# A four-layer perceiver kernel: layer 1's expert products re-ordered over column tiles, and layer 3's chunk loop written out

### What is the reference?

```python
# layer 1, feed-forward: T=128 rows, E=32 experts, cap=5 rows each, G=16 adapters
probs = softmax(gelu([x, stats(x)] @ r1_w.T + r1_b) @ r2_w.T)
topp, topi = top_k(probs, 2)
idx = ...                                  # the best 5 routed rows of each expert
up = einsum('eci,eji->ecj', x[idx], w_up)  # w_up 32 x 1024 x 256
gate, upv = split(up, 2, axis=-1)
hact = silu(gate) * upv
ye = einsum('ecj,eoj->eco', hact, w_down)  # w_down 32 x 256 x 512
out = zeros((T, 256)).at[idx].add(w * ye)
# 16 adapters on all rows: a_up 256 x 256, a_down 256 x 128 each
ag, av = split(einsum('tc,gjc->tgj', x, a_up), 2, axis=-1)
out = out + einsum('tg,tgo->to', gw, einsum('tgj,goj->tgo', silu(ag) * av, a_down))

# layer 3, cross attention: 16 heads of 64
q, k, v = heads(x @ Wq), heads(context @ Wk), heads(context @ Wv)
out = softmax(q @ k.T * 64 ** -0.5) @ v @ Wo
```

### Which lines change?

It gives the experts of layer 1 these parts: the buffers and first eight loads are moved into a block of their own ahead of the layer's small attention; up products run with the expert innermost (for each half and each k, four matmuls into four column tiles), as do the down products; two pairs of banks alternate, and the next group's up products are placed between the parts of this group's work; the vector work is re-ordered to match. In layer 3's cross attention the loop body becomes 12 chunks (48 steps), run once, and the last two chunks stay behind it.

```diff
+AHEAD_EXPERTS = 8
@@ wide_attention
-    BODY = 2 * groups
+    CHUNKS = NCH - 2
+    BODY, TAIL = CHUNKS * groups, 2 * groups
-    LOOPS = NCH // 2
+    LOOPS = (NCH - 2) * groups // BODY
...
-            with pe.Fori(0, LOOPS - 1) as i:
+            with pe.Fori(0, LOOPS) as i:
                 for st in range(BODY):
                     slots(i, st, True, True)
-            for st in range(BODY):
-                slots(LOOPS - 1, st, st + 1 < BODY, st + 2 < BODY)
+            for st in range(TAIL):
+                slots(LOOPS, st, st + 1 < TAIL, st + 2 < TAIL)
@@ new, called by program() behind layer 1's cross attention
+def first_experts(core):
+
+    nc, held = core.nc, ExitStack()
+    up = held.enter_context(nc.sbuf_tensor("experts_up", [P, AHEAD_EXPERTS, DT, 1024], F32, side="right"))
+    down = held.enter_context(nc.sbuf_tensor("experts_down", [P, AHEAD_EXPERTS, 4, D], F32, side="right"))
...
+        def _(sp):
+            for e in range(AHEAD_EXPERTS):
+                sp.dma_start(up[:, e], core.dram["w_up"][e]).then_inc(up_in[e], 16)
+                sp.dma_start(down[:, e], core.dram["w_down"][e]).then_inc(down_in[e], 16)
@@ l1_ffn, sync
-            for e in range(E):
-                if e >= RING:
-                    sp.wait_ge(up_used, e - RING + 1)
-                sp.dma_start(up[:, e % RING], core.dram["w_up"][e]).then_inc(up_in[e % RING], 16)
-                if e >= RING:
-                    sp.wait_ge(down_used, e - RING + 1)
-                sp.dma_start(down[:, e % RING], core.dram["w_down"][e]).then_inc(down_in[e % RING], 16)
+            ups(2)
+            for q in range(3, GROUPS):
+                ups(q)
+                downs(q - 1)
+            downs(GROUPS - 1)
@@ l1_ffn, vector
             for q in range(GROUPS):
...
+                nc.vector.tensor_tensor(hact[:], sg[:], ps[:, bank + 1, :], ALU.mult).then_inc(hact_ready, 1)
+                adaptive_gate(2 * q)
                 dve.wait_ge(hactT_in_psum, q + 1)
                 nc.vector.tensor_copy(hactT[:].rearrange("p k n -> p (k n)"), ps[:, 2, :]).then_inc(hactT_ready, 1)
+                adaptive_sum(2 * q)
+                adaptive_gate(2 * q + 1)
+                adaptive_sum(2 * q + 1)
                 dve.wait_ge(down_used, PER * (q + 1))
                 nc.vector.tensor_copy(ye[:, q], ps[:, 3, 0:D]).then_inc(ye_ready, 1)
@@ l1_ffn, tensor
+            def up_products(q, n):
+                bank = up_bank(q)
+                if n == 0:
+                    for e in range(q * PER, (q + 1) * PER):
+                        pe.wait_ge(up_in[e % UPS], 16 * (e // UPS + 1))
+                    if q > 1:
+                        pe.wait_ge(hact_ready, q - 1)
+                for k in range(DT):
+                    for j in range(PER):
+                        e = q * PER + j
+                        last = nc.tensor.matmul(ps[j * SLOTS:(j + 1) * SLOTS, bank + n, :],
+                                                xeT[:, k, e * SLOTS:(e + 1) * SLOTS],
+                                                up[:, e % UPS, k, n * INTER:(n + 1) * INTER],
+                                                start=(k == 0), stop=(k == DT - 1))
+                        if n == 1 and k == DT - 1:
+                            last.then_inc(up_used, 1)
...
+            for n in range(2):
+                up_products(0, n)
             for q in range(GROUPS):
-                for j in range(PER):
-                    e = q * PER + j
-                    pe.wait_ge(up_in[e % RING], 16 * (e // RING + 1))
...
-                    for n in range(2):
-                        for k in range(DT):
-                            last = nc.tensor.matmul(ps[j * SLOTS:(j + 1) * SLOTS, n, :],
...
+                more = q + 1 < GROUPS
+                adaptive_in(2 * q)
+                if more:
+                    up_products(q + 1, 0)
                 pe.wait_ge(hact_ready, q + 1)
...
                 transposed(nc, ps, 2, hact, INTER // P, ident, hactT_in_psum)
+                adaptive_out(2 * q)
+                adaptive_in(2 * q + 1)
+                if more:
+                    up_products(q + 1, 1)
+                adaptive_out(2 * q + 1)
                 pe.wait_ge(hactT_ready, q + 1)
                 if q:
                     pe.wait_ge(ye_ready, q)
-                for j in range(PER):
...
+                down_products(q)
```

More of the change, by code:

```diff
@@ L875, in lower @@
             def lower(i, c, k):
-                pool.wait_ge(hi_ready, i * (4 * DT) + (2 * (DT * c + k) + 2))
+                pool.wait_ge(hi_ready, i * (CHUNKS * 2 * DT) + (2 * (DT * c + k) + 2))
                 nc.gpsimd.tensor_tensor(clo[:, c % 2, k], ctxb[:, k], chi[:, c % 2, k].bitcast(F32),
@@ L930, in _, with body @@
             step_max(0, 0)
-            def body(i, more):
-                for st in range(BODY):
-                    if st + 1 < BODY or more:
+            def body(i, steps, more):
+                for st in range(steps):
+                    if st + 1 < steps or more:
                         if st % groups == groups - 1 and more:
@@ L938, in body @@
                         step_max(i, st + 1)
-            with pool.Fori(0, LOOPS - 1) as i:
-                body(i, True)
-            body(LOOPS - 1, False)
+            with pool.Fori(0, LOOPS) as i:
+                body(i, BODY, True)
+            body(LOOPS, TAIL, False)
         @block.scalar
@@ L948, in upper @@
                 k, cols = n // 2, slice((n % 2) * BLK, (n % 2 + 1) * BLK)
-                act.wait_ge(ctx_in, i * 32 + 16 * (c + 1))
+                act.wait_ge(ctx_in, i * (CHUNKS * 16) + 16 * (c + 1))
                 if wait:
-                    act.wait_ge(v_in_psum, i * (2 * groups * TPC) + groups * TPC * (c - 1))
+                    act.wait_ge(v_in_psum, i * (CHUNKS * groups * TPC) + groups * TPC * (c - 1))
                 nc.scalar.activation(chi[:, c % 2, k, cols], ctxb[:, k, cols], ACT.Copy).then_inc(hi_ready, 1)
@@ L1022, in _ @@
             slots(0, -1, True, True, False)
-            with act.Fori(0, LOOPS - 1) as i:
+            with act.Fori(0, LOOPS) as i:
                 for st in range(BODY):
                     slots(i, st, True, True, True)
-            for st in range(BODY):
-                slots(LOOPS - 1, st, st + 1 < BODY, st + 2 < BODY, False)
+            for st in range(TAIL):
+                slots(LOOPS, st, st + 1 < TAIL, st + 2 < TAIL, False)
         @block.vector
@@ L1174, in _ @@
             slots(0, -1, True, True)
-            with dve.Fori(0, LOOPS - 1) as i:
+            with dve.Fori(0, LOOPS) as i:
                 for st in range(BODY):
                     slots(i, st, True, True)
-            for st in range(BODY):
-                slots(LOOPS - 1, st, st + 1 < BODY, st + 2 < BODY)
+            for st in range(TAIL):
+                slots(LOOPS, st, st + 1 < TAIL, st + 2 < TAIL)
             dve.wait_ge(acc_free, STEPS + 1)
@@ L1236, in key @@
                 if g == 0 and hb == 0:
-                    pe.wait_ge(lo_ready, i * (2 * DT) + DT * (c + 1))
+                    pe.wait_ge(lo_ready, i * (CHUNKS * DT) + DT * (c + 1))
                 out = free(i, at)
@@ L2078, in cross_weights @@
             core.weight("xbo") if "xbo" in has else None)
+def first_experts(core):
+    nc, held = core.nc, ExitStack()
+    up = held.enter_context(nc.sbuf_tensor("experts_up", [P, AHEAD_EXPERTS, DT, 1024], F32, side="right"))
+    down = held.enter_context(nc.sbuf_tensor("experts_down", [P, AHEAD_EXPERTS, 4, D], F32, side="right"))
+    up_in = [nc.alloc_semaphore(f"up_in{n}") for n in range(AHEAD_EXPERTS)]
+    down_in = [nc.alloc_semaphore(f"down_in{n}") for n in range(AHEAD_EXPERTS)]
+    core.experts = up, down, up_in, down_in
+    with nc.Block() as block:
+        @block.sync
+        def _(sp):
+            for e in range(AHEAD_EXPERTS):
+                sp.dma_start(up[:, e], core.dram["w_up"][e]).then_inc(up_in[e], 16)
+                sp.dma_start(down[:, e], core.dram["w_down"][e]).then_inc(down_in[e], 16)
+    return held
 def l1_ffn(core):
@@ L2092, in l1_ffn, with up_bank @@
     GROUPS = E // PER
-    RING = 8
+    UPS, DOWNS = AHEAD_EXPERTS, AHEAD_EXPERTS
+    def up_bank(q):
+        return 6 * (q % 2)
     with Scope(core, "l1f") as s:
@@ L2113, in l1_ffn @@
         wselT = s.sb("wselT", [P, GROUPS, P])
-        up = s.sb("up", [P, RING, DT, 2 * INTER])
-        down = s.sb("down", [P, RING, INTER // P, D])
+        up, down, up_in, down_in = core.experts
         sg, hact = s.sb("sg", [P, INTER]), s.sb("hact", [P, INTER])
@@ L2129, in l1_ffn @@
             "hactT_ready ye_ready a_in_psum asig_done ah_ready ay_in_psum ay_added out_in_psum")
-        up_in = s.signals(" ".join(f"up_in{n}" for n in range(RING)))
-        down_in = s.signals(" ".join(f"down_in{n}" for n in range(RING)))
         a_in = s.signals("a_in0 a_in1")
@@ L2136, in _, with ups, downs @@
         def _(sp):
-            for e in range(E):
-                if e >= RING:
```

(93 more changed lines are left out.)

### What does the profiler show before the change?

One profiled execution on the slowest core, in us unless ns is written; L12 is line 12 of the kernel. 1 busy time (PEld: TensorE's weight loads), 2 busy tenths in 40 slices (PEclk: granted clock), 3 DMA queues, 4 the chain that ended last, 5 costly groups with the idle time before them and its releaser, 6 DMA issues. The chain is left out here.

```text
span 3237.3 us, 79976 instructions
## 1 busy us (share of the span) xinstructions
PE 2756.2 (85%) x32394; PEld 2149.0 (66%) x32394; DVE 2202.4 (68%) x3880; ACT 1917.4 (59%) x2968; POOL 1215.2 (38%) x1347
## 2 busy tenths in 40 slices
PE   6999999956899999975886754899999999999995
PEld 4777777744677777752435643687878787878874
DVE  6787878845778777754115756577777777777773
ACT  3777777731677777761004711576767676767772
POOL 2777777720677777750103301211111111111110
PEclk7999999976999999996787756899999999999997
DMA  2000000010000000005764520000000000000002
GB/s 112 25 14 24 24 25 24 2 48 23 24 25 24 13 24 24 13 24 210 280 243 147 160 82 23 13 13 14 13 14 13 14 13 14 13 14 13 2 2 85
DMA packets 33144, 153.19 MB, mean 47 GB/s; under 512 B 3328, under 2 KB 3584, under 8 KB 27392
## 3 DMA queue, kind: packets, MB, share of 16 engines
q1 hardware_dynamic: 30720, 141.63, 12.1%
q0 software_dynamic: 2048, 6.29, 0.6%
HBM read 147.78 MB, written 0.13 MB: 46 GB/s over the span
## 5 line engine op out<-in xcount | busy, mean ns | idle before, releaser
L1134 DVE TENSOR_TENSOR l3x_plo<-l3x_p,l3x_phi 128x512 f16<-128x512 f32 x392 | 290.7, 742 | 120.4 <-ACT l3x_phi L995 115.4
L887 POOL TENSOR_TENSOR l3x_negated<-l3x_shift,l3x_maxima 128x4 f32<-128x4 f32 x56 | 33.0, 589 | 714.6 <-DVE l3x_maxima L1120 714.6
L994 ACT ACTIVATE l3x_p<-psum,l3x_unscale 128x512 f32<-128x512 f32 x392 | 269.3, 687 | 42.1 <-PE psum L1289 38.3
L409 ACT ACTIVATE l0x_p<-psum 128x1024 f32<-128x1024 f32 x196 | 201.4, 1027 | 132.4 <-PE psum L667 99.2
L409 ACT ACTIVATE l1x_p<-psum 128x1024 f32<-128x1024 f32 x196 | 201.3, 1027 | 132.2 <-PE psum L667 99.1
L313 POOL TENSOR_TENSOR l1x_plo<-l1x_p,l1x_phi 128x1024 f16<-128x1024 f32 x98 | 221.9, 2265 | 148.1 <-ACT l1x_phi L410 148.0
L313 POOL TENSOR_TENSOR l0x_plo<-l0x_p,l0x_phi 128x1024 f16<-128x1024 f32 x98 | 221.9, 2264 | 147.9 <-ACT l0x_phi L410 147.8
L995 ACT ACTIVATE l3x_phi<-psum,l3x_unscale 128x512 f16<-128x512 f32 x392 | 267.3, 682 | 0.0
L1116 DVE TENSOR_REDUCE l3x_maxima<-psum 128x1 f32<-128x448 f32 x448 | 256.6, 614 | 0.8 <-PE psum L1263 0.7
L505 DVE TENSOR_REDUCE l1x_maxima<-psum 128x1 f32<-128x448 f32 x448 | 248.4, 618 | 12.6 <-DVE l1x_vrest L494 0.9
L505 DVE TENSOR_REDUCE l0x_maxima<-psum 128x1 f32<-128x448 f32 x448 | 248.3, 618 | 12.3 <-DVE l0x_vrest L494 7.5
(11 more groups left out here) (828 smaller groups left out, 9778.7 us busy)
## 6 DMA issues: line engine op xcount, KB each, us to landing
l1f_up<-w_up SPq DMA_DIRECT2D x32, 1024.0 KB, 11.0
l1f_down<-w_down SPq DMA_DIRECT2D x32, 512.0 KB, 9.4
l0x_ctx<-ctxT SPq DMA_DIRECT2D x14, 896.0 KB, 4.6
l1x_ctx<-ctxT SPq DMA_DIRECT2D x14, 896.0 KB, 4.7
l2x_ctx<-ctxT SPq DMA_DIRECT2D x28, 448.0 KB, 4.1
l2x_ctx<-ctx SPq DMA_DIRECT2D x28, 448.0 KB, 3.5
l3x_ctx<-ctxT SPq DMA_DIRECT2D x14, 896.0 KB, 4.7
l3f_w<-mlps SPq DMA_DIRECT2D x3, 2180.0 KB, 8.0
```

The costliest lines, as they stand in the source:

```text
L409: nc.scalar.activation(p32[:, u], src, ACT.Exp)
L994: nc.scalar.activation(shape(p32[:, at % 2]), src, ACT.Exp, scale=unscale[:, g:g + 1])
L1134: nc.vector.tensor_tensor(plo[:, at % 2], p32[:, at % 2], phi[:, at % 2], ALU.subtract).then_inc(plo_ready, 1)
```

### How long did it take before?

| what | value |
|---|---|
| median of 3 runs (lowest to highest) | 3206.68 us (3202.92 to 3233.73) |
| the profiled execution, its own time | 3239.39 us |
| its span in the profile | 3237.3 us |
| mean granted TensorE clock | 0.912 |
| PE busy | 2756.2 us (85%) |
| PEld busy | 2149.0 us (66%) |
| DVE busy | 2202.4 us (68%) |
| ACT busy | 1917.4 us (59%) |
| HBM read | 147.78 MB, 46 GB/s over the span |
| instructions in the span | 79976 |

### What was expected?

Layer 1's expert stage was taken as bound by TensorE's order of work, with transfers close to binding after the change. Sum: 3206.7 - 52 (experts) - 16 (layer 3's loop) = 3139 us, range 3110 to 3170.

### Faster or slower?

Change in run time: -1.3%.

The changed kernel took 3170.2 us (median of 4 runs, 3168.2 to 3173.5), against 3207.2 us before (4 runs); the ratio is 0.9868, with an interval of 0.9827 to 0.9910.

What follows compares the result with a forecast made beforehand.

Steps and rivals of the forecast that it cites:

- loading the first eight experts' weights earlier: Layer 1's expert stage: loading the first eight earlier gives nothing by itself, since they were there when the products began.
- The expert stage was to lose 52 us: Layer 1's expert stage: 135 us against 192 us, 57 us less, of which 52 us were counted.
- 18.3 us, from 391 GB/s: Layer 1's expert stage: a group's 7.2 MB of transfers last 18.3 us at the initial fill's 391 GB/s; six groups charged.
- shorter products: Layer 1's up products: consecutive matmuls in four different column tiles overlap, 4.9 us less per group.
- the next group's products in the waits: Layer 1's expert stage: the next group's up products fill most of the 4.2 us PE waited for ScalarE and VectorE.
- The up products were to fall to 4.0 us a group: Layer 1's up products: from 8.9 us a group to 4.0 us, as 32 weight loads of 124 ns each.
- 15 to 16 us of a group: Layer 1's expert stage: PE alone would need some 15 to 16 us per group, and transfers come close to binding.
- The loop of layer 3 was to lose 16 us: Layer 3's cross attention: straight code removes five loop returns at 2.7 to 4 us, about 16 us.

### Why was the prediction right in its direction and 31 us too low?

The kernel took 3170 us where I had forecast 3139 us: 37 us were saved, not 68. The step that failed is the one on loading the first eight experts' weights earlier. The main cause of the measured time is that the expert stage of layer 1 went from TensorE's pace to that of its weight transfers, which is worth 49 us, and that 24 us of it were given back by the block in which the first eight experts are loaded. The written-out loop of layer 3 adds 12 us.

- *The early loads were taken to give nothing, and to cost nothing.* The prediction has no term for the block in which the first eight experts' weights are now loaded, ahead of the layer's small attention; this is the step that failed. That they give nothing is shown: with the same loads issued at the start of the feed-forward block the stage took 156.3 us instead of 156.5 us. But the kernel as a whole took 3146.4 us then, 23.8 us less than the changed one. The new block has one engine at work, SyncE, and ends for all of them only when its last load is issued; 16 loads (12.6 MB) are more than it issues at once, single issues take up to 4.84 us, and VectorE waited 26.0 us for the next stage where it had waited 3.2 us. I had read the diff for what the loads bring and not for who waits behind them, though the trace before had an issue of 5.4 us in the same burst of loads.
- *The expert stage was to lose 52 us.* It lost about 49, as the remainder of the other two: with the loop of layer 3 put back the changed kernel took 3182.0 us, 24.8 us under the 3206.8 us of before, and the block hides another 23.8 us. The reason, that the stage would go from TensorE's pace nearly to that of the transfers, was right. A group took 24 us with the DMA engines busy for 0.76 of it and takes 17 us at a share of 1.02 and 411 GB/s; the prediction put 18.3 us, from 391 GB/s. With half of each up matrix left out of the loads, and all products kept, the kernel took 16.4 us less. The traces show 71.5 us less for the stage, not 49. Both kept traces of the kernel before are of executions about 28 us longer than its usual ones (3235.0 and 3239.4 us against 3199 to 3212 us), most of it in this stage; four of its 34 other runs are as long, and no run of the changed kernel is. The prediction's sum was taken from such a trace, gave 57 us and was shaded to 52: it came close to 49 partly by luck, because it stayed short of what its own trace was to show.
- *Two means, one floor.* The prediction added two savings: shorter products, by changing the column tile with each matmul, and the next group's products in the waits. With only the order of the matmuls changed, the kernel before went from 3208.3 to 3176.3 us, 32 of the 49 us, and its groups ran at 411 GB/s. The new order also gathers the waits for the four experts' loads ahead of the group, and no run did that alone. With the next group in flight and the experts one after the other again, the changed kernel took 3176.3 us, 6 us more than with the new order, at 409 to 412 GB/s. In that run the up products still changed tile after every four recorded matmuls, and not after eight as in the kernel before, so what the filled waits bring without any change to the products is not shown.
- *The up products were to fall to 4.0 us a group, 32 weight loads of 124 ns, and the down products were given no saving.* TensorE was to need 15 to 16 us of a group and needs 11.4 to 12.0 us. The 124 ns were the length of one weight load and not their spacing (256 of them kept the engine busy for 21.2 us, 83 ns each). Nor were they a limit: a group's 32 down-product weight loads ran in 1.45 us, 45 ns each, beside their matmuls in 1.93 us, where the down products had taken 5.6 us in the mean. The up products took 1.92 us for 16 at a granted clock of 1.00 and 3.64 us at 0.50, 5.1 us a group in the mean; the 120 ns each of the first are near 124 ns only by chance, as the weight loads did not set them. Weight loads for different column tiles overlap as well. The Trainium skill, TensorEngine Tiling (Array Packing), Key Properties, says that different tiles can run weight loads and matmuls in parallel; the trace agrees. Being wrong here did not change the time much, as the transfers bound first.
- *The loop of layer 3 was to lose 16 us.* With the old loop put back the changed kernel took 11.8 us more, and the stage is 14.3 us shorter in the changed kernel's trace than in the one before (1191.0 to 1176.7 us). The mechanism was right: the five steps behind a return took 21.9 to 23.5 us, 16 us more in all than their counterparts, which take 19.4 us each now; why the whole gives less is open. The fetch of 48 straight steps cost nothing that shows: with the loop written out PE has no wait without a releaser in the stage, where the kernel before had five, 11.8 us in all and up to 2.5 us each. The Trainium skill, Runtime: NRT & Kernel Launch, Instruction fetch mechanics, says that a taken branch to a target outside the fetched window has to fetch its page before the engine goes on. The five waits fit it, but no run here tells the fetch from the branch.

The terms that were missed add up: 24 us for the block, 3 us in the experts, 4 us in the loop, together the 31 us. The block and the loop were each measured by a run of their own; the experts' share is what is left, so the sum closes by its making.

### What carries over to other kernels?

A load issued early is free only while its issue is: look in a trace how many of a burst are issued quickly (eight of 16 here), and issue them in a block where the other engines have work, not in one that they must all leave together. Where a stage's transfers already run at three quarters of what a burst in the same trace reaches, only about a quarter of the stage can be won from the compute, and two ways to win it are not to be added. Compare the time of the traced execution with the median before a stage is sized from its trace. And where an experiment is to put an old order back, check in its trace that the old pace came back too.

### What did the runs show of the hardware?

- Float32 matmuls of 128x32 weights, issued with the column tile changing each time, run with their weight loads overlapped. In the changed kernel's timeline (start, length; the second line is the weight loads):

```profile
1618.21 1.93 PE L2365 MATMUL psum<-experts_down,l1f_hactT 128*32 128x256 f32 x32
```

```profile
1618.21 1.45 PEld L2365 LDWEIGHTS psum<-experts_down,l1f_hactT 128*32 128x32 f32 x32 [0.33 <-issue]
```

  With one expert's eight matmuls behind each other, in the changed kernel otherwise as it is, the same 32 took 4.59 us, also at a granted clock of 1.00. The up products (128x32 weights, 512 columns) took 0.27 us each with eight in a row in one tile, and 0.11 to 0.12 us each with a change of tile after one or after four. The eight in a row also had a wait for a load between one expert and the next, the others had none within a group; which of the two makes the difference, the runs don't show.
- Loads of 0.5 and 1 MB from SyncE's queue, with the adapters' from GpSimd's, reach 407 to 413 GB/s at a DMA share of 1.02 over stretches of 17 to 19 us. The Trainium skill, DMA: Bandwidth & Descriptors, Where 436 GB/s comes from, has 435 GB/s as the ceiling of the path into SBUF; the trace agrees, staying 5 to 6% under it.
- In a burst of 16 loads of 1 and 0.5 MB on SyncE's queue the first eight issues took 0.3 to 0.8 us each and the last eight 17.8 us together, the longest 4.84 us; the other engines left that block only when the last was issued. In the kernel before, the same burst had its first long issue (2.17 us) at the twelfth load.
- One kernel has long executions among its usual ones on the same chip: 3234 to 3245 us at a mean granted clock of 0.908 to 0.913 against 3199 to 3212 us at 0.921 to 0.929. Both traced executions and four of 34 others were long. None of the 24 runs of the kernels with other expert code was; why, the runs don't show.
